# Band masks of an attention stage: from mask matmuls on the turned scores to selects on the exponentials

## The chip, the cores and the metric

The program runs on all 8 NeuronCores of one Trainium2 chip. Each core computes its own share, and nothing is exchanged between them. The metric is the device time in microseconds of the slowest core. The engines are named as the profile names them: PE (TensorE, with PEld for its weight loads), DVE (VectorE), ACT (ScalarE), POOL (GpSimd) and SP (SyncE, which here only issues DMAs).

## The reference, cut to what matters

The reference is two transformer-like layers on x of shape 4 x 1024 x 128. The stage that is changed is the attention of the first layer: 16 heads of 8 features, and for each query three softmaxes of its own, whose results are added and divided by 3:

```python
attn = einsum('bhnd,bhmd->bhnm', q, k) * scale
band = abs(idx[:, None] - idx[None, :]) <= 128
local_out  = softmax(where(band, attn, -inf)) @ v      # the band
topk_out   = softmax(q @ k[top 256 tokens of the head]) @ v[...]   # the chosen
global_out = softmax(q @ k[:64]) @ v[:64]              # the global keys
out = (local_out + topk_out + global_out) / 3
x = x + out @ Wo.T + bo + ...
```

With tiles of 128 tokens, a query tile t meets its own tile of keys in full, and of each neighbour tile (t-1 and t+1) a triangle: of tile t-1 the keys whose index in the tile is at least the query's, of tile t+1 those whose index is at most the query's.

## The kernel before, in words

The program is a row of stages, one after the other, with a barrier between them. The changed stage is `attend_local` (line 1101 on); in the profiled execution it takes from about 317 to 514 us of the 1653 us. It works in 32 *quads*: quad j is query tile t = j // 4 and four heads, q = j % 4. Tile t = 0 and t = 7 have one neighbour tile, the other six have two, so 24 quads have two neighbour blocks and 8 have one.

Each quad goes through two passes.

- *First pass*, `score`, for the maxima: the scores with queries on the partitions are built in PSUM (tiles a_psS), in three pairs of units (p = 0, 1, 2). The neighbour blocks get their band mask from two small matmuls per unit (`mask`, recorded on L1168, tables `masks` and `eye`) which add 0 or -1e30. DVE reduces each unit to negated maxima (`maxima`, L1372, L1375, L1377) in `nmax`.
- Every two quads, POOL's `split(k)` (L1425 to L1431) takes `nmax` apart into three bf16 parts; PE's `turn_rows(k)` (L1256) turns them; ACT's `rows_out(k)` (L1341) copies them to SBUF; and SP issues 8 DMAs (L1158), which write them as extra contraction rows into `qst`. So the second pass's matmuls give score minus maximum by themselves.
- *Second pass*, `turned_score`: the same scores turned, keys on the partitions (tiles a_psE), again three pairs of units. p = 0 and p = 1 are `main_unit` (chosen, global and own keys); p = 2 is `off_unit`, the neighbour blocks: two heads' neighbour blocks side by side in a unit, 512 columns with two neighbours and 256 with one. `off_unit` first puts the mask into PSUM (two matmuls per unit with table `masksT`, L1168), then adds the scores (L1172). ACT takes the exponentials of each unit into `prT` (L1329). r = 0 and r = 1 are the two halves of PE's rows, and their units are issued in turn, so that they run side by side.
- `weigh` (L1270, L1277) multiplies the exponentials with the values and accumulates in a_psO. Once per tile (four quads): ACT's `evacuate` (L1335), PE's `turn_back` (L1289), DVE's `normalize` (L1386, L1388), POOL's `add_kinds` (L1437, L1439, which writes `otok`), PE's `turn_tokens` (L1295, which waits for `otok`), ACT's `tokens_out` (L1345), PE's `project` (L1300, L1301), DVE's `add`.

The order on each engine is written out by hand, as one loop over i on each. Iteration i of PE is, with LAG = 4:

```python
for p in range(3):
    score(i, p)
    turned_score(i - LAG, p)
    if p == 1 and i % 2 == 0: turn_rows(i // 2 - 1)
    weigh(i - LAG - 1, p)
if (i - LAG - 5) % 4 == 0: turn_back(...)
if (i - LAG - 6) % 4 == 0: turn_tokens(...)
if (i - LAG - 7) % 4 == 0: project(...)
```

`turned_score(j, 0)` waits for the rows of its pair of quads, `half_ready(j // 2)`; that bites where j, and with it i, is even. POOL's iteration i is `split(i // 2 - 1)` where i is even, then `add_kinds` where (i - 10) % 4 == 0. So `add_kinds(t)` and the `turn_tokens(t)` that waits for it have the same i: 10, 14, ..., 38. ACT's iteration is `evacuate` or `tokens_out` if due, then the six exponentials with `rows_out` between the fourth and the fifth.

Below, an iteration with `add_kinds` is called an A iteration (i = 10, 14, ..., 38), the even iteration between two of them a B iteration.

Of the kernel before, what the change touches and what calls it, by code (L numbers as in the profile page):

```python
# [24 lines left out]
BF16 = mybir.dt.bfloat16  # L25
ACT = mybir.ActivationFunctionType
ALU = mybir.AluOpType
# [4 lines left out]
P = 128  # L32
# [767 lines left out]
SIDE = 64  # L800
# [301 lines left out]
def attend_local(nc, w, X, ident, qst, kst, vpad, ksel, vsel):  # L1102
# [3 lines left out]
    QUADS = TB * H // 4  # L1106
    UNITS = 6
    BANKS = 3
    LAG = 4
    GLOB_AT = 3 * P  # L1110
    with ExitStack() as ctx:
        m = Memory(nc, ctx, "a_")
        eye, identb = m.sb("eye", [P, 2, P], BF16), m.sb("identb", [P, P], BF16)
        masks, masksT = m.sb("masks", [P, 2, 2, P], BF16), m.sb("masksT", [P, 2, 4, P], BF16)
        wo, bo, ones = m.sb("wo", [P, D]), m.sb("bo", [1, D]), m.sb("ones", [1, P])
        kglob, vglob = m.sb("kglob", [P, H // 2, P], BF16), m.sb("vglob", [P, H, 32])
        nmax, rest = m.sb("nmax", [P, 2, 2, 4, KINDS]), m.sb("rest", [P, 2, 8 * KINDS])
# [1 line left out]
        rows = m.sb("rows", [8 * KINDS * SP3, 2, P], BF16)  # L1119
        prT = m.sb("prT", [P, 2, UNITS, 512])  # L1120
        osb, rz, on = m.sb("osb", [P, 512]), m.sb("rz", [P, H, KINDS]), m.sb("on", [P, H, KINDS, HD])
        two, otok, oT = m.sb("two", [P, H, HD]), m.sb("otok", [P, D]), m.sb("oT", [P, P])
# [1 line left out]
        psE = [m.ps(f"psE{j}", [P, 512]) for j in range(BANKS)]  # L1124
        psO, psM = m.ps("psO", [P, 512]), m.ps("psM", [P, 512])
        s = {n: m.sem(n) for n in """loaded const zeros glob_rows glob scores0 scores1 maxed high rest mid parts rows_ps rows_sb
            rows sums0 sums1 probs weighed o_sb back rz normed two otok oT_ps oT y added""".split()}
        block = ctx.enter_context(nc.Block())
        scores, sums = (s["scores0"], s["scores1"]), (s["sums0"], s["sums1"])

# [5 lines left out]
        def side(r, n=KR):  # L1136
            return slice(r * SIDE, r * SIDE + n)
# [4 lines left out]

        @block.sync
        def _(sp):
            for dst, name in ((eye, "eye_halves"), (identb, "identb"), (masks, "band_halves"), (masksT, "band_turned"),
                              (wo, "Awo"), (bo, "Abo")):
                sp.dma_start(dst[:], w[name]).then_inc(s["loaded"], 16)
            sp.wait_ge(s["zeros"], 2)
            for r in range(2):
                sp.dma_start(kglob[r * SIDE + KS:r * SIDE + KR, :, 0:NGLOB],  # L1150
                             w["global_rows"].broadcast_to([KINDS * SP3, H // 2, NGLOB])).then_inc(s["glob_rows"], 16)
            for k in range(QUADS // 2):
                t = k // 2
                sp.wait_ge(s["rows_sb"], k + 1)
                for l in range(8):
                    r, pair = l % 2, (k % 2) * 4 + l // 2
                    at = (r * 4 + l // 2) * KINDS * SP3
                    sp.dma_start(qst[r * SIDE + KS:r * SIDE + KR, pair, t * P:(t + 1) * P],  # L1158
                                 rows[at:at + KINDS * SP3, k % 2]).then_inc(s["rows"], 16)

        @block.tensor
        def _(pe):
            pe.wait_ge(s["loaded"], 6 * 16)
            pe.wait_ge(s["const"], 1)

            def mask(out, table, r, first):
                for half in range(2):
                    yield lambda half=half: pe.matmul(out, eye[side(r, SIDE), half], table(half), start=(first and half == 0),  # L1168
                                                      stop=False, skip_group_check=True)

            def mm(out, stationary, moving, start=False):
                return lambda: pe.matmul(out, stationary, moving, start=start, stop=True, skip_group_check=True)  # L1172
# [46 lines left out]
            def off_unit(j, p, r):  # L1219

                t, q, near = quad(j)
                ps = psE[(UNITS * j + 2 * p + r) % BANKS]
                off = [kb for kb in near if kb != t]
                which = slice(None) if len(off) == 2 else slice(int(off[0] > t), None, 2)
                yield from mask(ps[:, 0:2 * len(off) * P], lambda half: masksT[side(r, SIDE), half, which], r, True)
                for a in range(2):
                    pair = 2 * q + a
                    for b, kb in enumerate(off):
                        c = (a * len(off) + b) * P
                        yield mm(ps[:, c:c + P], kst[side(r), pair, kb * P:(kb + 1) * P], qst[side(r), pair, t * P:(t + 1) * P])  # L1230

            def turned_score(j, p):
                n = UNITS * j + 2 * p
# [25 lines left out]
            def weigh(j, p):  # L1259
                t, q, near = quad(j)  # L1260
                if p == 0:
                    pe.wait_ge(s["probs"], UNITS * (j + 1))
                    if q == 0 and t:
                        pe.wait_ge(s["o_sb"], t)
                off = [kb for kb in near if kb != t]
                main = [(0, lambda h: vsel[:, h, 0]), (1, lambda h: vsel[:, h, 1]), (2, lambda h: vglob[:, h]),
                        (3, lambda h: vpad[:, t, h])]
                for b, v in main[2 * p:2 * p + 2]:
                    for i in range(4):
                        pe.matmul(psO[32 * i:32 * i + 32, q * P:(q + 1) * P], v(4 * q + i),  # L1270
                                  prT[:, j % 2, i, b * P:(b + 1) * P], start=(b == 0), stop=False, skip_group_check=True)
                if p < 2:
                    return
                for b, kb in enumerate(off):
                    for i in range(4):
                        c = (i // 2 * len(off) + b) * P
                        d = pe.matmul(psO[32 * i:32 * i + 32, q * P:(q + 1) * P], vpad[:, kb, 4 * q + i],  # L1277
                                      prT[:, j % 2, 4 + i % 2, c:c + P], start=False, stop=(b == len(off) - 1),
                                      skip_group_check=True)
                d.then_inc(s["weighed"], 1)  # L1280
# [124 lines left out]
        @block.gpsimd  # L1405
        def _(pool):
            pool.memset(kglob[:], 0.0).then_inc(s["zeros"], 1)
            pool.memset(vglob[:], 0.0).then_inc(s["zeros"], 1)
            pool.wait_ge(s["zeros"], 2)
            for r in range(2):  # L1410
                pool.tensor_copy(kglob[side(r, KS), :, 0:NGLOB], kst[side(r, KS), :, 0:NGLOB]).then_inc(s["glob"], 1)
            pool.wait_ge(s["glob"], 2)
            pool.tensor_copy(vglob[0:NGLOB, :, GLOBAL * VK:(GLOBAL + 1) * VK], vpad[0:NGLOB, 0, :, 0:VK]).then_inc(s["glob"], 1)

            def split(k):

                flat = "p r h k -> p (r h k)"
                part = parts[:, k % 2].rearrange("p r h k n -> p (r h k) n")
                m_, r_ = nmax[:, k % 2].rearrange(flat), rest[:, 0]
                pool.wait_ge(s["maxed"], 2 * UNITS * (k + 1))  # L1420
                if k == 0:
                    pool.wait_ge(s["glob"], 3)
                if k >= 2:
                    pool.wait_ge(s["rows_ps"], k - 1)
                pool.tensor_copy(part[:, :, 0], m_).then_inc(s["high"], 1)  # L1425
                pool.wait_ge(s["high"], k + 1)
                pool.tensor_tensor(r_, m_, part[:, :, 0], ALU.subtract).then_inc(s["rest"], 1)
                pool.wait_ge(s["rest"], k + 1)
                pool.tensor_copy(part[:, :, 1], r_).then_inc(s["mid"], 1)
                pool.wait_ge(s["mid"], k + 1)  # L1430
                pool.tensor_tensor(part[:, :, 2], r_, part[:, :, 1], ALU.subtract).then_inc(s["parts"], 1)  # L1431

            def add_kinds(t):
                pool.wait_ge(s["normed"], t + 1)
                if t:
                    pool.wait_ge(s["oT_ps"], t)
                pool.tensor_tensor(two[:], on[:, :, 0], on[:, :, 1], ALU.add).then_inc(s["two"], 1)  # L1437
                pool.wait_ge(s["two"], t + 1)
                pool.tensor_tensor(otok[:].rearrange("p (h d) -> p h d", d=HD), two[:], on[:, :, 2], ALU.add)\  # L1439
                    .then_inc(s["otok"], 1)  # L1440

            for i in range(QUADS + LAG + 5):
                if i and i % 2 == 0 and i // 2 - 1 < QUADS // 2:
                    split(i // 2 - 1)
                if i >= LAG + 6 and (i - LAG - 6) % 4 == 0:
                    add_kinds((i - LAG - 6) // 4)

# [652 lines left out]
def constants(batch, half):  # L2100

    bf16 = np.dtype("bfloat16")
    c = {}
# [10 lines left out]
    base = (hd + 0.4 * WD) / (1.4 * WD)  # L2114
# [23 lines left out]

    halves = lambda a: np.tile(a.reshape((2, SIDE) + a.shape[1:]).swapaxes(0, 1), (2,) + (1,) * a.ndim)
    c["eye_halves"] = halves(c["identb"])  # L2140
    c["band_halves"], c["band_turned"] = halves(band), halves(np.tile(band[:, ::-1], (1, 2, 1)))
    kind = np.arange(KINDS * SP3) // SP3
    c["band_rows"] = np.tile((kind == BAND)[:, None, None], (1, 1, N)).astype(bf16)
    c["global_rows"] = np.tile((kind == GLOBAL)[:, None, None], (1, 1, NGLOB)).astype(bf16)
# [142 lines left out]
```

## Time and profile before

| | us |
|---|---|
| median of 3 runs | 1654.33 (1651.03 to 1689.5) |
| profiled execution, its own time | 1654.84 |
| span of its slowest core, core 7 | 1653.0 |
| span of the other cores | 1646.1 to 1652.1 |
| PE busy over the span | 1231.4 (74%) |
| DVE busy | 1147.1 (69%) |
| ACT busy | 843.4 (51%) |
| POOL busy | 723.1 (44%) |

All engines but PE are well below full over the whole span, but these are means over some ten stages with limits of their own. A change inside one stage is read from that stage alone: what each engine does there, and which wait ends last. The clock of a window is the share of TensorE's full 2.4 GHz that was granted, so 0.50 is 1.2 GHz. In a timeline row with a count (x4), the microseconds run from the first one's start to the last one's end; matmuls overlap, and the start of the next row says when PE's time moved on.

### The profile page before, as it was taken

What the parts mean: (1) busy time and instruction counts of PE and PEld (TensorE: products, weight loads), DVE (VectorE), ACT (ScalarE), POOL (GpSimd) and SP (SyncE); (2) the same over time, 40 slices, a digit from 0 to 9 for tenths busy, and PEclk for the clock granted to TensorE, in tenths of its full rate; (3) what the DMA queues carried; (4) which work ended last, traced back from release to release, by engine and by line L of the source; (5) the groups of instructions that cost most, each with busy time, mean ns of one, the idle gap of its engine ahead of it and who ended that gap; (6) DMA issues with size and microseconds to landing.
All of it is one profiled execution on the core that took longest, in us unless ns stands there. A gap on an engine that the chain in (4) does not pass through costs nothing. (4 is left out here: it accounts for less than half of the span.)

```text
span 1653.0 us, 35850 instructions; the slowest of 8 cores (1646.1 to 1653.0 us)
## 1 busy us (share of the span) xinstructions
PE 1231.4 (74%) x13217; PEld 864.2 (52%) x13217; DVE 1147.1 (69%) x2962; ACT 843.4 (51%) x2182; POOL 723.1 (44%) x966
## 2 busy tenths in 40 slices
PE   5334442779986623999937898898888888889886
PEld 3113331546655312666625666666666666666665
DVE  4559996767750844888727777777777777777773
ACT  1112221146663012777616676676766766767662
POOL 1223331001111020000029788787887787878770
PEclk9766665879996755999959999999999999999987
DMA  6140000000000006321150000200200200200000
GB/s 196 48 97 1 1 0 2 15 4 5 5 4 18 0 7 139 96 68 72 40 160 1 1 2 2 71 2 2 70 2 2 71 2 2 70 2 2 2 2 9
DMA packets 31289, 53.31 MB, mean 32 GB/s; under 512 B 8512, under 2 KB 23370, under 8 KB 30044
## 3 DMA queue, kind: packets, MB, share of 16 engines
q1 hardware_dynamic: 30156, 49.44, 10.2%
q10 hardware_dynamic: 960, 1.57, 0.5%
q8 instruction: 107, 1.75, 0.4%
q14 instruction: 66, 0.54, 0.1%
HBM read 46.57 MB, written 4.13 MB: 31 GB/s over the span
## 5 line engine op out<-in xcount | busy, mean ns | idle before, releaser
L562 ACT ACTIVATE w_pr<-w_psS,w_nmax,w_rn 128x96 f32<-128x96 f32 x480 | 200.7, 427 | 182.3 <-DVE w_nmax L643 181.9
L756 POOL TENSOR_TENSOR w_rn<-w_ssm,w_half 128x8 f32<-128x8 f32 x120 | 207.5, 1729 | 0.0
L396 PE MATMUL w_psQK<-w_wqkv,w_xsT 128*128 128x512 f32 x240 | 134.3, 643 | 16.5 <-DMA w_scales<-scales_dram 11.5
L625 DVE TENSOR_TENSOR w_tc<-w_psQK,w_rot 128x256 f32<-128x256 f32 x240 | 100.6, 419 | 54.6 <-ACT w_sq L540 54.6
L402 PE MATMUL w_psV<-w_wqkv,w_xsT 128*96 128x256 f32 x480 | 134.7, 407 | 0.0
L1329 ACT ACTIVATE a_prT<-a_psE 128x512 f32<-128x512 f32 (+1 forms) x192 | 100.9, 578 | 66.3 <-PE a_psE L1172 65.1
L402 PEld LDWEIGHTS w_psV<-w_wqkv,w_xsT 128*96 128x96 f32 x480 | 84.3, 176 | 81.3 <-issue 66.1
L629 DVE TENSOR_TENSOR w_tsn<-w_psQK,w_rot 128x128 f32<-128x128 f32 x480 | 114.9, 281 | 0.0
L739 POOL TENSOR_TENSOR w_pr<-w_pr,w_rz 128x384 f32<-128x384 f32 x120 | 99.2, 827 | 18.2 <-DVE w_rz L647 18.2
L1600 DVE CUSTOM_DVE_ANT_0 c_z<-c_ps,c_bt 128x1024 f32<-128x1024 f32 x80 | 97.1, 1215 | 14.1 <-DMA c_bt<-bias 14.0
L731 POOL MEMSET w_kT<- 128x5376 f32 x1 | 4.6, 4577 | 233.7 <-POOLq L73 233.7
L1574 ACT ACTIVATE c_pr<-c_z,c_nmax 128x1024 f32<-128x1024 f32 x80 | 91.3, 1141 | 26.3 <-DVE c_nmax L1600 26.0
L453 PE MATMUL w_psO<-w_prT,w_v 96*64 96x64 f32 x1920 | 83.0, 229 | 18.6 <-DVE XNW L701 18.0
L562 ACT ACTIVATION_READ_ACCUMULATOR w_pr<-w_psS,w_nmax,w_rn 128x1 f32 x480 | 95.2, 198 | 0.0
L540 ACT ACTIVATE w_sq<-w_psQK 128x512 f32<-128x512 f32 x120 | 71.9, 599 | 38.5 <-PE w_psQK L396 38.4
L1517 PE MATMUL c_ps<-ident,c_pr 128*128 128x128 f32 x640 | 90.4, 286 | 0.0
L1517 PEld LDWEIGHTS c_ps<-ident,c_pr 128*128 128x128 f32 x640 | 71.1, 144 | 35.0 <-issue 32.4
L647 DVE RECIPROCAL w_rz<-w_zs 128x4 f32<-128x4 f32 x120 | 21.0, 175 | 98.2 <-ACT w_pr L562 98.2
L453 PEld LDWEIGHTS w_psO<-w_prT,w_v 96*64 96x64 f32 x1920 | 67.1, 138 | 42.0 <-issue 41.2
L749 POOL TENSOR_TENSOR w_qk<-w_tc,w_tsn 128x256 f32<-128x256 f32 x120 | 87.0, 725 | 0.0
L751 POOL TENSOR_TENSOR w_kadd<-w_tc,w_tsn 128x256 f32<-128x256 f32 x120 | 87.0, 725 | 0.0
L1375 DVE TENSOR_REDUCE a_nmax<-a_psS 128x1 f32<-128x384 f32 (+1 forms) x128 | 63.8, 519 | 26.7 <-PE a_psS L1172 25.0
(334 smaller groups left out, 3254.7 us busy)
## 6 DMA issues: line engine op xcount, KB each, us to landing
c_bt<-bias SPq DMA_DIRECT2D x16, 768.0 KB
w_wqkv<-Wqkv_dram SPq DMA_DIRECT2D x6, 1536.0 KB
w_wo<-Wo_dram SPq DMA_DIRECT2D x6, 512.0 KB
V<-x_dram SPq DMA_DIRECT2D x4, 512.0 KB, 4.6
ln_w1T<-e_w1T_dram SPq DMA_DIRECT2D x1, 2048.0 KB
ln_w<-e_w_dram SPq DMA_DIRECT2D x1, 2048.0 KB
qst<-a_rows SPq DMA_DIRECT2D x128, 2.2 KB
w_w<-W_dram SPq DMA_DIRECT2D x6, 341.0 KB
```

Of the source, the lines that this page charges most:

```text
L396: pe.matmul(psQK[:], xsT[:, WIN + t * P:WIN + (t + 1) * P], wqkv[:, b, u, 0:2 * GW], start=True, stop=True)\
L402: mm = pe.matmul(psV[0:KW, p * GW:(p + 1) * GW], xsT[:, at:at + KW], wqkv[:, b, u, 2 * GW:3 * GW], start=True, stop=True, skip_group_check ...
L453: mm = pe.matmul(psO[h % 2 * WD:(h % 2 + 1) * WD, h // 2 * P + p * HALF:h // 2 * P + (p + 1) * HALF], v[:, n % VR, p, h * WD:(h + 1) * WD] ...
L562: e = act.activation(pr[:, n % PRR, h, :], psS[:, h % 2, h // 2 * KW:(h // 2 + 1) * KW], ACT.Exp, bias=nmax[:, n % 2, h:h + 1], scale=rn[: ...
L625: dve.tensor_tensor(tc[:, n % 2, j], qkv[:, j], rot[:, b, t:t + 1, j, 0, :].broadcast_to([P, GH, WD]), ALU.mult)
L629: r = dve.tensor_tensor(tsn[:, n % 2, j, :, a], qkv[:, j, :, z], rot[:, b, t:t + 1, j, 1, a].broadcast_to([P, GH, 32]), ALU.mult)
L739: pool.tensor_tensor(part_, part_, rz[:, n % PRR].rearrange("p (h a) -> p h a", a=1).broadcast_to([P, GH, KW]), ALU.mult).then_inc(s["scal ...
L756: pool.tensor_tensor(rn[:, n % RNR], ssm[:, n % 2], half[:], ALU.pow).then_inc(s["rinv"], 1)
L1329: act.activation(prT[:, j % 2, u, 0:width], psE[n % BANKS][:, 0:width], ACT.Exp).then_inc(s["probs"], 1)
L1517: mm = pe.transpose(psT[k][:, j * P:(j + 1) * P], pr[:, n % RING, c:c + P], ident[:])
L1574: act.activation(pr[:, i % RING], z[:, i % 2], ACT.Exp, bias=nmax[:, i % 2:i % 2 + 1], scale=-1.0)\
L1600: dve.tensor_tensor_reduce(z[:, i % 2], psS(i), bt[:, h % 2, c:c + N], -1.0, 3.0e38, ALU.add, ALU.min, nmax[:, i % 2:i % 2 + 1]).then_inc( ...
```

## The change

The masks of the second pass go: `off_unit` issues no mask matmuls, its first score matmul of a unit starts the accumulation, and the table `masksT` with its DMA is gone, so PE waits for five loads and not six at the start of the stage. The exponentials of the neighbour blocks are taken of unmasked scores. POOL gets `keep_band(j, r)`: it waits for the exponentials of unit 4 + r of quad j and runs one `affine_select` for each neighbour block (two per call in 24 quads, one in 8), over 128 partitions x 2 x 128 f32, in place in `prT`; it keeps what lies in the band by comparing partition and column index, and writes 0 elsewhere. In POOL's loop both calls of quad i - 4 stand behind `split` and ahead of `add_kinds`. PE's `weigh(j, 2)` waits for a new semaphore, `masked`. The first pass keeps its masks.

```diff
--- before.py
+++ after.py
@@ -1111,7 +1111,7 @@
     with ExitStack() as ctx:
         m = Memory(nc, ctx, "a_")
         eye, identb = m.sb("eye", [P, 2, P], BF16), m.sb("identb", [P, P], BF16)
-        masks, masksT = m.sb("masks", [P, 2, 2, P], BF16), m.sb("masksT", [P, 2, 4, P], BF16)
+        masks = m.sb("masks", [P, 2, 2, P], BF16)
         wo, bo, ones = m.sb("wo", [P, D]), m.sb("bo", [1, D]), m.sb("ones", [1, P])
         kglob, vglob = m.sb("kglob", [P, H // 2, P], BF16), m.sb("vglob", [P, H, 32])
         nmax, rest = m.sb("nmax", [P, 2, 2, 4, KINDS]), m.sb("rest", [P, 2, 8 * KINDS])
@@ -1124,7 +1124,7 @@
         psE = [m.ps(f"psE{j}", [P, 512]) for j in range(BANKS)]
         psO, psM = m.ps("psO", [P, 512]), m.ps("psM", [P, 512])
         s = {n: m.sem(n) for n in """loaded const zeros glob_rows glob scores0 scores1 maxed high rest mid parts rows_ps rows_sb
-            rows sums0 sums1 probs weighed o_sb back rz normed two otok oT_ps oT y added""".split()}
+            rows sums0 sums1 probs masked weighed o_sb back rz normed two otok oT_ps oT y added""".split()}
         block = ctx.enter_context(nc.Block())
         scores, sums = (s["scores0"], s["scores1"]), (s["sums0"], s["sums1"])
 
@@ -1142,7 +1142,7 @@
 
         @block.sync
         def _(sp):
-            for dst, name in ((eye, "eye_halves"), (identb, "identb"), (masks, "band_halves"), (masksT, "band_turned"),
+            for dst, name in ((eye, "eye_halves"), (identb, "identb"), (masks, "band_halves"),
                               (wo, "Awo"), (bo, "Abo")):
                 sp.dma_start(dst[:], w[name]).then_inc(s["loaded"], 16)
             sp.wait_ge(s["zeros"], 2)
@@ -1160,7 +1160,7 @@
 
         @block.tensor
         def _(pe):
-            pe.wait_ge(s["loaded"], 6 * 16)
+            pe.wait_ge(s["loaded"], 5 * 16)
             pe.wait_ge(s["const"], 1)
 
             def mask(out, table, r, first):
@@ -1221,13 +1221,12 @@
                 t, q, near = quad(j)
                 ps = psE[(UNITS * j + 2 * p + r) % BANKS]
                 off = [kb for kb in near if kb != t]
-                which = slice(None) if len(off) == 2 else slice(int(off[0] > t), None, 2)
-                yield from mask(ps[:, 0:2 * len(off) * P], lambda half: masksT[side(r, SIDE), half, which], r, True)
                 for a in range(2):
                     pair = 2 * q + a
                     for b, kb in enumerate(off):
                         c = (a * len(off) + b) * P
-                        yield mm(ps[:, c:c + P], kst[side(r), pair, kb * P:(kb + 1) * P], qst[side(r), pair, t * P:(t + 1) * P])
+                        yield mm(ps[:, c:c + P], kst[side(r), pair, kb * P:(kb + 1) * P], qst[side(r), pair, t * P:(t + 1) * P],
+                                 start=(c == 0))
 
             def turned_score(j, p):
                 n = UNITS * j + 2 * p
@@ -1271,6 +1270,7 @@
                                   prT[:, j % 2, i, b * P:(b + 1) * P], start=(b == 0), stop=False, skip_group_check=True)
                 if p < 2:
                     return
+                pe.wait_ge(s["masked"], 2 * (j + 1))
                 for b, kb in enumerate(off):
                     for i in range(4):
                         c = (i // 2 * len(off) + b) * P
@@ -1430,6 +1430,17 @@
                 pool.wait_ge(s["mid"], k + 1)
                 pool.tensor_tensor(part[:, :, 2], r_, part[:, :, 1], ALU.subtract).then_inc(s["parts"], 1)
 
+            def keep_band(j, r):
+
+                t, _, near = quad(j)
+                after = [int(kb > t) for kb in near if kb != t]
+                pool.wait_ge(s["probs"], UNITS * j + 4 + r + 1)
+                p_ = prT[:, j % 2, 4 + r, 0:2 * len(after) * P].rearrange("p (a b q) -> p a b q", a=2, b=len(after))
+                for b, later in enumerate(after):
+                    d = pool.affine_select(p_[:, :, b], p_[:, :, b], [[0, 2], [1 if later else -1, P]], ALU.is_ge, 0.0,
+                                           base=0, channel_multiplier=-1 if later else 1)
+                d.then_inc(s["masked"], 1)
+
             def add_kinds(t):
                 pool.wait_ge(s["normed"], t + 1)
                 if t:
@@ -1442,6 +1453,9 @@
             for i in range(QUADS + LAG + 5):
                 if i and i % 2 == 0 and i // 2 - 1 < QUADS // 2:
                     split(i // 2 - 1)
+                for r in range(2):
+                    if 0 <= i - LAG < QUADS:
+                        keep_band(i - LAG, r)
                 if i >= LAG + 6 and (i - LAG - 6) % 4 == 0:
                     add_kinds((i - LAG - 6) // 4)
 
@@ -2138,7 +2152,8 @@
 
     halves = lambda a: np.tile(a.reshape((2, SIDE) + a.shape[1:]).swapaxes(0, 1), (2,) + (1,) * a.ndim)
     c["eye_halves"] = halves(c["identb"])
-    c["band_halves"], c["band_turned"] = halves(band), halves(np.tile(band[:, ::-1], (1, 2, 1)))
+    c["band_halves"] = halves(band)
+
     kind = np.arange(KINDS * SP3) // SP3
     c["band_rows"] = np.tile((kind == BAND)[:, None, None], (1, 1, N)).astype(bf16)
     c["global_rows"] = np.tile((kind == GLOBAL)[:, None, None], (1, 1, NGLOB)).astype(bf16)
```

## Rows read from the trace of the kernel before

**Rows 1.** busy time by 20 us windows (PE, PEld, DVE, ACT, POOL busy, clock, DMA)

```profile
380.00:400.00 20.00, 19.14 (x397) 12.65 (x393) 15.63 (x36) 13.68 (x28) 2.76 (x10) 1.00 0.02 4
```

**Rows 2.** instructions and waits of tile a_psE

```profile
L1168 PE MATMUL a_psE<-a_masksT,a_eye x128: 267/375/631, 341.7 to 504.7; 64*128 64x512 bf16 x96, 64*128 64x256 bf16 x32
...
  DMA qst<-a_rows: 23.2, 18
```

**Rows 3.** PE timeline (start us, us, engine, line, what, idle before) of the stage

```profile
392.49 0.29 PE L1172 MATMUL a_psE<-qst,ksel 57*128 57x128 bf16 x4
...
393.73 0.39 PE L1172 MATMUL a_psS<-ksel,qst 48*128 48x256 bf16 x4 [0.27 <-DVE a_nmax L1377]
...
395.42 0.59 PE L1168 MATMUL a_psE<-a_masksT,a_eye 64*128 64x512 bf16 x4
395.86 0.39 PE L1172 MATMUL a_psE<-qst,kst 57*128 57x128 bf16 x8
...
396.75 0.33 PE L1295 MATMUL a_psM<-ident,a_otok 128*128 128x128 f32 x1
...
402.74 0.28 PE L1172 MATMUL a_psE<-qst,ksel 57*128 57x128 bf16 x4
...
404.30 0.25 PE L1256 MATMUL a_psM<-a_identb,a_parts 128*72 128x128 bf16 x1
...
454.78 0.29 PE L1172 MATMUL a_psE<-qst,ksel 57*128 57x128 bf16 x4
```

**Rows 4.** timeline of SP's DMA queue, two sets of row transfers

```profile
395.65 5.88 SPq L1158 DMA_DIRECT2D qst<-a_rows  x8
...
447.73 5.88 SPq L1158 DMA_DIRECT2D qst<-a_rows  x8
```

**Rows 5.** ACT timeline of the same stretch

```profile
395.35 0.27 ACT L1341 ACTIVATE a_rows<-a_psM 72x128 bf16<-72x128 f32 x1
...
396.28 1.08 ACT L1329 ACTIVATE a_prT<-a_psE 128x512 f32<-128x512 f32 x2 [0.66 <-PE a_psE L1172]
...
403.22 2.27 ACT L1329 ACTIVATE a_prT<-a_psE 128x512 f32<-128x512 f32 x4 [1.15 <-PE a_psE L1172]
...
405.38 0.27 ACT L1341 ACTIVATE a_rows<-a_psM 72x128 bf16<-72x128 f32 x1
```

**Rows 6.** POOL timeline of the same stretch

```profile
393.09 0.46 POOL L1437 TENSOR_TENSOR a_two<-a_on 128x128 f32<-128x128 f32 x1 [0.71 <-DVE a_on L1388]
...
401.41 0.22 POOL L1425 CAST a_parts<-a_nmax 128x24 bf16<-128x24 f32 x1 [7.33 <-DVE a_nmax L1375]
```

**Rows 7.** POOL instructions by shape (busy us, mean ns, idle before)

```profile
L1411 POOL COPY a_kglob<-kst 48x512 bf16<-48x512 bf16 x2 | 1.2, 607 | 0.1
...
L1413 POOL COPY a_vglob<-vpad 64x144 f32<-64x144 f32 x1 | 0.3, 300 | 0.1
...
L1789 POOL TENSOR_TENSOR m_prod<-m_qkv 128x512 f32<-128x512 f32 x8 | 32.7, 4087 | 45.5 <-DVE m_o L1879 37.4 <-ACT m_qkv L1731 8.0
```

**Rows 8.** PE timeline, the longest waits for row transfers

```profile
359.82 0.39 PE L1172 MATMUL a_psE<-qst,ksel 57*128 57x128 bf16 x4 [2.73 <-DMA qst<-a_rows]
...
424.66 0.29 PE L1172 MATMUL a_psE<-qst,ksel 57*128 57x128 bf16 x4 [0.78 <-DMA qst<-a_rows]
...
466.84 0.29 PE L1172 MATMUL a_psE<-qst,ksel 57*128 57x128 bf16 x4 [1.81 <-DMA qst<-a_rows]
```

**Rows 9.** windows after two of these waits (the 1.00 or 0.50 is the clock)

```profile
359.20:366.00 6.80, 6.18 (x79) 3.61 (x79) 2.31 (x4) 2.48 (x6) 0.00 (x0) 0.50 0.01 3
468.60:471.80 3.20, 3.20 (x46) 1.93 (x50) 1.62 (x4) 1.43 (x4) 0.00 (x0) 0.50 0.00 1
```

**Rows 10.** the stage's start: SP timeline, and the waits of 316 to 323 us

```profile
318.07 0.43 SPq L1147 DMA_DIRECT2D a_masksT<-band_turned_dram  x1
...
PE a_psS L1168 <- DMA a_bo<-Abo_dram: 5.4, 1, 5.4
```

**Rows 11.** PE timeline near the stage's end

```profile
501.80 0.48 PE L1295 MATMUL a_psM<-ident,a_otok 128*128 128x128 f32 x1
```

## Prediction

> **What bounds the kernel now.** I read the windows of the changed stage first. From 380 to 400 us PE is busy 19.14 of 20 us at the full clock, DVE 15.63, ACT 13.68, POOL 2.76 [rows 1]. By that view alone PE is the bound, POOL is nearly empty, and matmuls taken from PE are worth their whole time. The next view, who waited for whom on the tile of the turned scores, speaks against it: 18 times PE waited for the row transfers, 23.2 us in all [rows 2]. So I followed one set of transfers through four timelines. ACT's rows_out starts at 395.35 [rows 5]; SP issues its eight DMAs from 395.65 for 5.88 us, until 401.53 [rows 4]; PE's turned_score(j, 0), which waits for them, starts at 402.74 [rows 3], 1.21 us behind the last issue. The set of 447.73 ends at 453.61 and PE starts at 454.78, 1.17 us behind it [rows 3, 4]. From that start ACT needs four exponentials until the next rows_out: 402.74 to 405.38, 2.64 us [rows 3, 5]. The loop is 2.64 + 0.30 + 5.88 + 1.2 = 10.0 us, which is just what two quads take (392.49 to 402.74 is 10.25, with a DVE wait of 0.27 in it) [rows 3]. PE's work and this loop are equally long: the loop of row transfers is a second bound right behind the first, and it holds no mask matmul of the second pass.
>
> **The masks that go.** One unit pair's masks stand from 395.42 to 395.86, 0.44 us of PE [rows 3]. 24 quads have this size and 8 have half of it: 24 x 0.44 + 8 x 0.22 = 12.3 us at full clock; the tile's view has the 128 matmuls [rows 2]. Where the transfer loop sets the pace, that time only turns into a longer wait at turned_score(j, 0): about 0.9 us per two quads. It is gained where PE alone sets the pace: the two quads from 359.82 on, at half clock for most of it [rows 8, 9], some 1.3 us, and the last quads behind the last transfer, some 0.6 us. At the start PE waits for the loads, the last of them bo [rows 10]; with one DMA issue less ahead of it (0.43 us and the gap, 0.47) all starts 0.5 us earlier. Sum of the gains: 2.4 us.
>
> **The selects themselves.** No row shows a select. The nearest are POOL's one-input copies: 300 ns for 144 elements per partition, 607 for 512 [rows 7], which brackets 256 elements between 0.30 and 0.61 us. With about 0.05 us between two instructions I take T = 0.5 us for each, bounds 0.35 and 0.66, since a select does a little more than a copy. That is 2.0 us per quad on an engine with 2.8 of 20 us busy: POOL does not become the bound. weigh(j, 2), which waits for `masked`, comes a whole iteration later, about 4.7 us behind the unit; exponentials (1.1) and selects (2.0) fit. So the new wait costs nothing at its own place.
>
> *A page's rule.* The nearest other row of POOL is a two-input multiply at 4087 ns for 512 elements, 8 ns each [rows 7]; it bounds a badly built loop, and gives the rival "slow selects" below. The Trainium skill, GPSIMD Engine Reference, section "Elementwise — side-by-side cycle accounting", says that branching on data costs about 12 cycles per element; the page works its figures with a 1.2 GHz clock, so a select that branches would be an estimated 2.6 us and not 0.5. No run shows yet which kind affine_select is.
>
> **What the selects push back: the term that decides.** POOL works in order. In an A iteration add_kinds(t) ran at 393.09 and took some 1.0 us (two adds of 0.46) [rows 6], long before PE's turn_tokens(t) at 396.75 [rows 3], which needs its result at the end of the *same* iteration. After the change both keep_band calls stand ahead of add_kinds, and they wait for the exponentials of the unit pair that PE issues last in that iteration. So PE gets there and waits for ACT, four selects and two adds, with nothing else queued that it may do. Worked out on the iteration from 392.49:
> - The DVE wait of 0.27 at 393.73 lies behind normalize, which now comes earlier; I take it as gone. The unmasked scores then start at 395.42 - 0.27 = 395.15.
> - ACT followed their start by 0.42 (395.86 to 396.28) [rows 3, 5] and needs 0.60 for one exponential: POOL can start at 396.2. The second exponential is ready by 396.7, before its turn.
> - Four selects, 4T = 2.0: 398.2. Two adds, 1.0: 399.2. Signal: PE resumes at 399.25.
> - PE arrives at 396.75 - 0.44 - 0.27 = 396.05, and stands 3.2 us.
> - From turn_tokens to the next turned_score(j, 0) PE has 402.74 - 396.75 - 0.44 = 5.55 us of work: it gets there at 404.8 where it was 402.74. The transfers are long there, so nothing absorbs it, and the loop of 10.0 us starts again from the late point.
>
> Each A iteration with four selects costs 0.07 + 4T = 2.1 us (1.5 to 2.7). There are six (i = 10 to 30). In i = 34 there is one select per call and one neighbour: turn_tokens was at 501.80 [rows 11]; the same sum gives 1.6 us. i = 38 has no selects left. In the trace one transfer of these six windows came 0.78 late and one 1.81 (424.66, 466.84) [rows 8]; such delays hide as much of the loss, 2.6 us. Sum: 6 x 2.1 + 1.6 - 2.6 = 11.6 us.
>
> **The clock behind the stall.** PE stood 2.73 us before 359.82 and 1.81 us before 466.84 [rows 8]. After the first the granted clock was 0.50 (1.2 GHz) from 359.2 to 366.0, after the second from 468.6 to 471.8 [rows 9]: 3.4 and 1.6 us of PE work lost. A stall of 3.2 us is longer than both, and PE's path to the next turned_score(j, 0) is what sets the time there. I take the middle of the two, 2.5 us, six times 15.0; behind the last, with little work left, 1.0. Below: nothing, if the clock holds. Above: 3.4 each, 20.
>
> **The split.** In odd iterations the selects now stand ahead of the next split, which ran at 401.41 [rows 6]; turn_rows at 404.30 [rows 3] waits for its last part. Scores from 400.1, exponential ready at 401.2, selects until 403.2, split 1.15: 404.3, while ACT takes the rows only at 405.38. At T = 0.5 this costs nothing; at 0.66 some 0.4 us in each B iteration.
>
> **Sum.** -2.4 + 11.6 + 15.0 + 1.0 = +25.2 us on the profiled execution's 1654.84, which is 0.5 above the median, so they are the same for this purpose: 1680 us, +1.5%.
>
> **The rivals.**
> - *Clock holds.* The stalls come, but no half clock behind them: -2.4 + 11.6 = +9.2, 1664 us. For it: the shorter of the two stalls lost only 1.6 us. Against: the clock fell after both, and the new stall is longer than either.
> - *Masks pay in full, no stall* (the other side). One mechanism: PE is the bound in every quad, and POOL's selects end before PE reaches turn_tokens, so the 12.3 us and the 0.5 come off: 1642 us. For it: 19.14 of 20 us busy. Against: PE starts 1.21 and 1.17 us behind the last issue in the two sets, so it is the transfers that release it, and add_kinds cannot start before PE's last units of the iteration have gone through ACT. It decides only where selects and adds together take less than the 0.9 us that the missing masks open, which even T = 0.35 does not reach.
> - *Masks hidden, stall hidden.* Only the 2.4 us show: 1652 us. It needs the same order of POOL to be harmless; same evidence against it.
> - *Slow selects.* At 8 ns an element T is 2.1 us. An A iteration then costs 0.07 + 8.4 = 8.5 us, and in a B iteration split ends about 6 us late for turn_rows: 14.5 us per four quads, six times 87, and 6 for the ends: about 1748 us. For it: compare-and-keep may be a loop unlike a copy. Against: between POOL's two copies it is 0.8 ns for each further element [rows 7].
>
> **How the numbers follow.** Chances: stall with lost clock 0.58, clock holds 0.16, masks pay 0.04, all hidden 0.07, slow selects 0.10, between or elsewhere 0.05. The likeliest gives 1680. Its own range is 1671 (T = 0.35 and 1.6 us of clock each: 6 x 0.6 + 6 x 0.9 less) to 1692 (T = 0.66, 3.4 us each, split late: 6 x 0.6 + 6 x 0.9 + 6 x 0.4 more, and up to 1 for clock lost in the longer transfer waits). The range takes in "clock holds" below and slower T above: 1660 to 1704. A measurement tells about 2% from no change, 33 us here: slower by more is 1687.4, which the likeliest case passes in some 3 of 10 (0.18) and slow selects always (0.10), with a little of the rest: 0.30. Faster by over 2% needs more than all masks are worth: 0.02. Within: 0.68.
>
> **What would show it.** Right: PE waits at turn_tokens (L1295) for POOL's otok seven times, about 3 us each; a granted clock of 0.50 in windows behind them; add_kinds behind the selects in POOL's timeline; longer waits of PE for the row transfers ahead of A iterations; SP's sets of eight still 5.9 us. Wrong: turn_tokens without a wait; selects of 1 us or more; the stage (317 to 514 us) shorter than before by over 5 us; waits on `masked` in weigh.

## The result and the profile after

The changed kernel takes 1669.22 us (median of 4 runs) against 1654.67 before. The ratio is 1.0094, 95% interval 1.0068 to 1.0119: slower by 0.9%, some 15 us. Ratios here compare fast runs alone, since some executions of any kernel run at a lower clock on one die and take longer; one of the 4 before (1689.5 us) is left out by this. The changed stage carries all of it. From the first score matmul to the last add into X, mean of the 8 cores, it took 190.0 us before and takes 206.0 after. This length, called the stage, is what the experiments below compare.

The page of the profile after gives the span; the slowest core is core 1:

```profile
span 1668.6 us, 35706 instructions; the slowest of 8 cores (1652.6 to 1668.6 us)
```

Who waited for whom on PE of that core, from 335 to 520 us (us in total, times, longest us):

```profile
PE a_psM L1295 <- POOL a_otok L1450: 15.3, 6, 2.6
PE a_psE L1172 <- DMA qst<-a_rows: 13.6, 9, 3.0
```

The first of these waits is new. POOL's timeline shows where it comes from: the selects stand between the end of the exponentials and the two adds.

```profile
400.23 1.48 POOL L1440 TENSOR_SCALAR_AFFINE_SELECT a_prT<-a_prT 128x256 f32<-128x256 f32 x4 [3.05 <-ACT a_prT L1329]
401.68 0.45 POOL L1448 TENSOR_TENSOR a_two<-a_on 128x128 f32<-128x128 f32 x1
402.21 0.45 POOL L1450 TENSOR_TENSOR a_otok<-a_two,a_on 128x128 f32<-128x128 f32 x1
```

The adds had 2.7 us to spare before [rows 3, 6]; now POOL's otok ends at 402.66, and PE, in its timeline, resumes right behind it:

```profile
396.52 0.29 PE L1172 MATMUL a_psE<-qst,ksel 57*128 57x128 bf16 x4 [0.92 <-DMA qst<-a_rows]
...
402.72 0.33 PE L1295 MATMUL a_psM<-ident,a_otok 128*128 128x128 f32 x1 [2.62 <-POOL a_otok L1450]
...
408.27 0.28 PE L1172 MATMUL a_psE<-qst,ksel 57*128 57x128 bf16 x4
...
418.28 0.29 PE L1172 MATMUL a_psE<-qst,ksel 57*128 57x128 bf16 x4 [0.92 <-DMA qst<-a_rows]
```

Read it as a sum. From the resumed turn_tokens to the next turned_score(j, 0) PE has 408.27 - 402.72 = 5.55 us of work, as forecast. The missing masks are there too: PE waits 0.92 us for the row transfers ahead of an A iteration, where it hardly waited before. From one A iteration to the next it is 21.76 us; before, four quads took 20.23 where no transfer came late (382.51 to 402.74, its end in [rows 3]). One select takes (the tile's view: min/median/max ns)

```profile
L1440 POOL TENSOR_SCALAR_AFFINE_SELECT a_prT<-a_prT x112: 404/406/416, 345.1 to 525.4; 128x256 f32<-128x256 f32 x112
```

and four in a row 1.48 us, so T is 0.36. The forecast 0.07 + 4T then is 1.5, just what this stretch shows. In others the clock fell as well. Windows behind six of the stalls (the same columns as [rows 9], the clock third from the end):

```profile
378.60:385.20 6.60, 6.60 (x93) 4.09 (x93) 3.57 (x8) 2.89 (x6) 0.00 (x0) 0.55 0.02 4
402.70:408.00 5.30, 5.17 (x101) 3.55 (x103) 3.71 (x9) 3.54 (x7) 0.81 (x3) 1.00 0.02 5
424.50:431.00 6.50, 6.50 (x101) 4.29 (x103) 3.79 (x9) 3.54 (x7) 0.81 (x3) 0.74 0.02 4
449.60:456.00 6.40, 6.40 (x85) 4.02 (x89) 3.36 (x8) 2.68 (x6) 0.00 (x0) 0.50 0.02 4
474.00:480.00 6.00, 5.99 (x77) 3.72 (x77) 2.94 (x7) 2.45 (x5) 0.00 (x0) 0.50 0.02 5
499.00:505.00 6.00, 6.00 (x99) 3.94 (x101) 3.19 (x8) 3.54 (x7) 1.07 (x3) 0.72 0.02 4
```

The first five of these stalls are 2.62 us each, the sixth 2.18; a seventh, 1.67, follows. Behind them the clock stayed full once, fell for a part of the window twice, and was at 1.2 GHz for all or nearly all of it three times.

### The profile page after: what moved, and what is told of

It is laid out like the page before. It is cut to its first block and busy times, and to the rows that moved or that the text cites. A ratio compares the mean times of both kernels' runs of the same rounds, so it can differ in the third digit from the quotient of the medians.

```text
span 1668.6 us, 35706 instructions; the slowest of 8 cores (1652.6 to 1668.6 us)
## 1 busy us (share of the span) xinstructions
PE 1223.1 (73%) x13089; PEld 859.0 (51%) x13089; DVE 1148.1 (69%) x2962; ACT 843.1 (51%) x2182; POOL 763.7 (46%) x1078
## 5 line engine op out<-in xcount | busy, mean ns | idle before, releaser
L396 PE MATMUL w_psQK<-w_wqkv,w_xsT 128*128 128x512 f32 x240 | 134.3, 643 | 16.8 <-DMA w_scales<-scales_dram 12.1
L1614 DVE CUSTOM_DVE_ANT_0 c_z<-c_ps,c_bt 128x1024 f32<-128x1024 f32 x80 | 97.0, 1213 | 13.7 <-DMA c_bt<-bias 13.6
L1440 POOL TENSOR_SCALAR_AFFINE_SELECT a_prT<-a_prT 128x256 f32<-128x256 f32 x112 | 41.7, 406 | 121.2 <-ACT a_prT L1329 121.2
```

Source lines behind the costliest of these rows:

```text
L396: pe.matmul(psQK[:], xsT[:, WIN + t * P:WIN + (t + 1) * P], wqkv[:, b, u, 0:2 * GW], start=True, stop=True)\
L1614: dve.tensor_tensor_reduce(z[:, i % 2], psS(i), bt[:, h % 2, c:c + N], -1.0, 3.0e38, ALU.add, ALU.min, nmax[:, i % 2:i % 2 + 1]).then_inc( ...
```

## The experiments

The table has all of them. The stage and the two columns behind it are means over the cores, in us. "otok" and "transfers" are PE's waits on tile otok and on the row transfers, without those of its weight loads (PEld), which mostly stand beside them in the same time. The last column takes both from the stage, so it holds PE's work, its smaller waits and what a lower clock adds.

| kernel | time, us | ratio to before (95%) | stage | otok | transfers | rest |
|---|---|---|---|---|---|---|
| before | 1652.2 to 1654.7 | | 190.0 | 2.2 | 10.5 | 177.3 |
| the change | 1669.2 | 1.0094 (1.0068 to 1.0119) | 206.0 | 19.4 | 12.3 | 174.3 |
| adds first | 1651.4 | 1.0004 (0.9975 to 1.0033) | 188.6 | 2.2 | 16.2 | 170.2 |
| no masks, no selects | 1649.4 | 0.9985 (0.9966 to 1.0004) | 185.7 | 2.2 | 17.2 | 166.3 |
| masks and selects | 1676.9 | 1.0164 (1.0124 to 1.0203) | 214.5 | 19.7 | 8.2 | 186.6 |
| PE filled | 1663.9 | 1.0068 (1.0044 to 1.0091) | 199.9 | 4.8 | 13.6 | 181.5 |
| before, two transfers | 1639.4 | 0.9909 (0.9888 to 0.9931) | 174.6 | 2.2 | 0 | 172.4 |
| adds first, two transfers | 1629.4 | 0.9858 (0.9844 to 0.9873) | 166.8 | 2.2 | 0 | 164.6 |
| the change, two transfers | 1657.5 | 1.0032 (1.0016 to 1.0049) | 195.8 | 19.8 | 0 | 176.0 |
| selects doubled | 1706.7 | 1.0325 (1.0307 to 1.0343) | 241.4 | 29.4 | 6.7 | 205.3 |
| two transfers, no masks, no selects | 1624.3 | 0.9860 (0.9794 to 0.9926) | 164.3 | 2.2 | 0 | 162.1 |

**Adds first.** The order of POOL's loop alone.

```diff
+                if i >= LAG + 6 and (i - LAG - 6) % 4 == 0:
+                    add_kinds((i - LAG - 6) // 4)
                 for r in range(2):
                     if 0 <= i - LAG < QUADS:
                         keep_band(i - LAG, r)
-                if i >= LAG + 6 and (i - LAG - 6) % 4 == 0:
-                    add_kinds((i - LAG - 6) // 4)
```

> The changed kernel, but POOL's add_kinds stands ahead of the two keep_band calls of its iteration; nothing else moves. By the stage is meant, here and below, the time from the first score matmul to the last add into X, mean of the 8 cores: 190.0 us before, 206.0 after the change. My theory (the adds queued behind the selects cost it all, the transfer loop hides the masks): no wait of PE for otok, stage 187.5, time 1652. Rival, masks pay in full once the order is right: stage 178, time 1642. Rival, the selects or the wait on masked themselves cost: the stage stays near 206 and the time at 1669.

The stall is gone: 17.4 us of stage come back, and the whole is no different from before. POOL's timeline on core 4: the adds run at once behind the split, the selects later, and PE's turn_tokens finds otok ready.

```profile
387.33 0.45 POOL L1448 TENSOR_TENSOR a_two<-a_on 128x128 f32<-128x128 f32 x1
387.86 0.46 POOL L1450 TENSOR_TENSOR a_otok<-a_two,a_on 128x128 f32<-128x128 f32 x1
390.33 1.48 POOL L1440 TENSOR_SCALAR_AFFINE_SELECT a_prT<-a_prT 128x256 f32<-128x256 f32 x4 [2.02 <-ACT a_prT L1329]
```

```profile
390.13 0.33 PE L1295 MATMUL a_psM<-ident,a_otok 128*128 128x128 f32 x1
...
396.90 0.28 PE L1172 MATMUL a_psE<-qst,ksel 57*128 57x128 bf16 x4 [1.05 <-DMA qst<-a_rows]
```

The lower row is where the masks' time went: a wait for the transfers of 1.05 us. Over the cores these waits grew from 10.5 to 16.2 us, by 5.7. Two cores had a clock over the stage of 0.76 and 0.77 in this execution (0.85 to 0.89 on the others). On cores 4 to 7 alone the waits grew from 9.8 to 18.1, by 8.2, and the stage fell by 2.0: so the larger part of the 12.3 us of mask matmuls, but not all, became waiting.

**No masks, no selects.**

```diff
-                for r in range(2):
-                    if 0 <= i - LAG < QUADS:
-                        keep_band(i - LAG, r)
...
-                pe.wait_ge(s["masked"], 2 * (j + 1))
```

> The changed kernel without keep_band and without the wait on masked: the neighbour blocks are then not masked in the second pass, which part of the computation is left out. This is what the missing masks are worth with nothing in their place. My theory: within 1 us of the kernel with the adds first, stage 187.5, time 1652, since PE's 12.3 us become longer waits for the row transfers (23 us per core before, some 33 now). Rival, masks pay in full: 1642. Rival, selects cost something beyond the order: this kernel is faster than the one with the adds first by over 2 us.

This kernel computes no band mask in the second pass, so it only prices the masks. With nothing in their place they are worth 4.3 us of stage, not 12.3, and PE's waits for the transfers grow by 6.7 us, from 10.5 to 17.2. The 23 and 33 us in the expectation count PE and PEld together. The pace shows how near the two bounds were, on core 4 at full clock:

```profile
388.57 0.29 PE L1172 MATMUL a_psE<-qst,ksel 57*128 57x128 bf16 x4 [0.82 <-DMA qst<-a_rows]
...
398.39 0.28 PE L1172 MATMUL a_psE<-qst,ksel 57*128 57x128 bf16 x4 [0.59 <-DMA qst<-a_rows]
...
408.22 0.29 PE L1172 MATMUL a_psE<-qst,ksel 57*128 57x128 bf16 x4 [0.82 <-DMA qst<-a_rows]
```

Four quads take 19.65 us where they took 20.23, and PE waits for the rows in every pair. The transfer loop thus is 9.8 us long, just under PE's 10.1.

The stage lies 2.9 us below the kernel with the adds first. With a clock of 0.86 to 0.89 here, part of the 2.9 is the clock; on cores 4 to 7 alone it is 2.2. That is just over the 2 us from which the rival (the selects cost something beyond the order) was to hold: a cost of some 2 us is not ruled out.

**Masks and selects.**

```diff
+                yield from mask(ps[:, 0:2 * len(off) * P], lambda half: masksT[side(r, SIDE), half, which], r, True)
```

> The changed kernel with the mask matmuls and their table put back, the selects kept in the same order. My theory: the masks count only where PE is on the path: at the start, once ahead of each stall and once behind it, so some 0.9 us for each of six A iterations and 2 for the ends: 7 us above the changed kernel, 1676, stage 213. Rival, every mask counts: 12.5 above, 1682. Rival, the masks are hidden everywhere: 1669 to 1670.

8.5 us of stage above the change, forecast 7; 1676.9 us against 1676. The profiled execution took 1689.5 us, the longest of six, so the stage may stand a little high. PE's waits for the transfers fall from 12.3 to 8.2, so they hide a part of the masks. That the rest is paid behind the stalls, where PE is the path, fits but was not shown separately.

**PE filled.**

```diff
             def turn_tokens(t):
+                if 0 < t < 7:
+                    pe.wait_ge(s["normed"], t + 1)
+                    pe.wait_ge(s["rows_sb"], min(2 * t + 5, QUADS // 2))
+                    for _ in range(44):
+                        pe.matmul(psM[:, 3 * P:4 * P], identb[:], identb[:], start=True, stop=True, skip_group_check=True)
                 pe.wait_ge(s["otok"], t + 1)
```

> The changed kernel, with 44 extra 128-column bf16 matmuls (some 2.5 us at full clock) on PE in the six stalls ahead of turn_tokens, into a part of psM that nobody reads then. The stall stays as long, but PE is not idle in it. My theory, that the lower clock behind the stalls is a good part of the loss: the clock stays at 1.00 behind the stalls, and the time falls by 6 to 10 us, to 1661, stage 198. Rival, the clock is not what costs: 1669 as the changed kernel, or a little more.

More work on PE, and the stage is 6.1 us shorter (the time 5.3, where 6 to 10 were expected). The clock over the stage is 0.89, against 0.83 in the change. The windows of core 2 have the full clock from 400 us to 500:

```profile
400.00:420.00 20.00, 18.55 (x391) 13.05 (x389) 14.91 (x33) 12.73 (x26) 7.96 (x25) 1.00 0.02 4
420.00:440.00 20.00, 18.57 (x392) 13.36 (x390) 14.57 (x33) 12.34 (x26) 8.55 (x26) 1.00 0.02 5
440.00:460.00 20.00, 19.23 (x399) 13.73 (x399) 14.28 (x32) 13.50 (x28) 7.34 (x22) 1.00 0.02 5
```

So the clock's part of the change's loss is at least 6.1 of 16.0 us: the first of the seven stalls has no filler and may still have its own. The filler is in "rest" here.

**Two transfers instead of eight.** First in the kernel before, then with the adds first, then in the change.

```diff
-                for l in range(8):
-                    r, pair = l % 2, (k % 2) * 4 + l // 2
-                    at = (r * 4 + l // 2) * KINDS * SP3
-                    sp.dma_start(qst[r * SIDE + KS:r * SIDE + KR, pair, t * P:(t + 1) * P],
-                                 rows[at:at + KINDS * SP3, k % 2]).then_inc(s["rows"], 16)
+                n = KINDS * SP3
+                for r in range(2):
+                    sp.dma_start(qst[r * SIDE + KS:r * SIDE + KR, (k % 2) * 4:(k % 2) * 4 + 4, t * P:(t + 1) * P],
+                                 rows[r * 4 * n:(r + 1) * 4 * n, k % 2]).then_inc(s["rows"], 16)
```

`parts` is laid out as (r, kind, part, head) for it, so that a half's 36 rows are in the order of the target.

> The kernel before, but the extra rows of a pair of quads go in two DMAs of 36 rows and not in eight of 9 (the parts are laid out so that a half's four pairs lie in one DMA); all else, masks too, as before. This takes the second bound away. My theory: issuing falls from 5.9 to about 1.5 us, the loop of row transfers from 10.0 to 5.6 us, PE's waits for rows (22 us) go but for the first, and PE is the bound: stage 190 to 170, time 1633. Rival, the loop is not set by the issuing but by how long the rows travel: stage 186 to 190, time 1650.

> The kernel with the adds ahead of the selects, and with two row transfers and not eight. My theory: with the loop of transfers out of the way the masks' 12.3 us of PE are worth their time: stage 12 us below the kernel before with two transfers, 158, time 1621. Rival, another bound lies right behind (DVE has 15.7 of 20 us, the selects delay the split): stage 3 to 8 below it only, 162 to 167, time 1626 to 1630.

> The changed kernel (adds behind the selects) with two row transfers. My theory: the stall at turn_tokens does not come from the transfers, so it stays at 2.6 us seven times and costs its time in full, with lost clock behind it: 18 to 26 us above the kernel with the adds first and two transfers, stage 176 to 184, time 1640 to 1647. Rival, PE has time in hand once the transfers are quick: under 8 us above it.

SP's queue in the kernel with the adds first: two issues in 1.59 us, where eight took 5.88 [rows 4].

```profile
390.06 1.59 SPq L1157 DMA_DIRECT2D qst<-a_rows  x2
```

No core waits for rows any more, and the kernel before gets 15.4 us of stage shorter (forecast 20). Its steady pace did not change: from 381.74 to 401.98, two pairs of quads, it is 20.24 us, as before. So in that stretch PE's own work set the pace, as it did before, and what went is the rest. In means over the cores, PE's 10.5 us of waits for rows are gone; its busy time fell from 162.1 to 155.1 us, with a clock over the stage of 0.93 and not 0.89; and its waits for DVE's maxima grew by 1.7. In this kernel the masks are worth 7.8 us (174.6 to 166.8), not 12.3: that is inside the rival's 3 to 8. And the stall costs 29.0 us (195.8 against 166.8), where 18 to 26 were forecast: PE's wait for otok is 17.6 us longer, and its busy time grew by 12.1 us at a clock of 0.85 and not 0.92. With eight transfers the waits for rows took up 3.9 us of it (16.2 to 12.3); no such wait is left here. The kernel with adds first and two transfers is the fastest of those that compute everything, 1.4% below before.

**Two transfers, no masks, no selects.** The two edits above together.

> Two row transfers, no mask matmuls in the second pass and no selects either (the neighbour blocks stay unmasked there, that part is left out). With two transfers the missing masks were worth 7.8 us of the stage (174.6 to 166.8), not the 12.3 of PE time that they are. Theory one, PE is no longer alone the bound (waits between PE and DVE): this kernel stands within 1 us of the one with the selects, stage 166. Theory two, the selects or the split behind them take the missing 4.5 us: stage 162 to 163, time 1625.

The stage is 164.3, between the two. (The interval is wide because one of the four runs took 1638.2 us.) Of the missing 4.5 us the selects, or the split behind them, take 2.5. A part of that shows as PE's waits for the split's parts, 1.0 us per core in the kernel with the adds first and none here:

```profile
PE a_psM L1254 <- POOL a_parts L1429: 1.0, 2, 0.7
```

Of the other 2.0, some 0.9 are PE's waits for DVE's maxima, 11.1 us per core in the kernel before with two transfers and 12.0 here. The cause of the rest stays open.

**Selects doubled.**

```diff
+                if j or r:
+                    pool.wait_ge(s["masked"], 2 * j + r)
+                for b, later in enumerate(after):
+                    pool.affine_select(spare[:, b], p_[:, :, b], [[0, 2], [1 if later else -1, P]], ALU.is_ge, 0.0,
+                                       base=0, channel_multiplier=-1 if later else 1)
```

> The changed kernel with every select run twice, the first time into a spare tile, so POOL's selects take 2.9 us per quad and not 1.4. My theory, each A iteration is late by 0.07 us and the selects: the stall grows from 2.6 to 4.0 us, 1.4 us more in six iterations and 0.7 in the last, 9.3 us, and the split behind them gets late in odd iterations for up to 4 more: stage 215 to 220, time 1679 to 1684. Rival, the stall is set by something other than the selects: within 3 us of the changed kernel.

The wait for otok grew by 10.0 us, where 9.3 were forecast, but the stage by 35.4: a miss. PE's timeline on core 4 shows a second stall, turn_rows waiting for the split, in 12 of the 16 pairs of quads:

```profile
404.83 0.25 PE L1256 MATMUL a_psM<-a_identb,a_parts 128*72 128x128 bf16 x1 [1.36 <-POOL a_parts L1432]
...
412.18 0.47 PE L1296 MATMUL a_psM<-ident,a_otok 128*128 128x128 f32 x1 [3.79 <-POOL a_otok L1456]
```

There PE waited 17.8 us for the parts. These idle times bring clock losses of their own (0.74 in the windows of 380 to 420 us). I had given the split 4 us and the clock none.

## Why the prediction was right, and where its terms were not

Direction and mechanism held. 1680 was forecast, in 1660 to 1704; 1669.2 came: +15 and not +25. One reading ahead of the sum was wrong. "18 times PE waited, 23.2 us in all" adds the waits of PE and of its weight loads, which stand in the same time. In the profile before, who waited for the row transfers:

```profile
  PEld a_psE L1172: 12.5, 10
  PE a_psE L1172: 10.7, 8
```

PE alone waited 8 times, 10.7 us. Nor do the rows show a wait of PE at 402.74 and 454.78, the two starts that the forecast put down to the transfers [rows 3]. Step by step:

- *The second bound behind PE.* Held: without masks and selects PE's waits for transfers grew by 6.7 us and the stage fell by only 4.3. Its evidence was weaker than the forecast took it to be, by the misread waits above; it is the experiments that show the second bound. Undersized: the masks' gain, 2.4 us with 0.5 at the start ahead of the stage. So 1.9 stand against the 4.3. I had found the two places where PE alone sets the pace, but between them the pace also rises, by 0.6 us per four quads, from PE's 20.23 to the loop's 19.65. That further gain is not had in the change, whose four quads take 21.76.
- *The selects.* T was taken as 0.5, the upper half of the bracket 0.35 to 0.66; it is 0.36. This alone is 6 x 0.56 + 0.3 = 3.7 us too many. The nearest row was the copy, and a select costs like one. The Trainium skill, GPSIMD Engine Reference, section "Elementwise — side-by-side cycle accounting", says that branching on data costs some 12 cycles per element. The trace does not show such a loop here, for which the forecast had estimated 2.6 us: 256 elements in 0.41 us are 1.6 ns each, fixed part included.
- *The adds behind the selects.* Held, the whole chain: seven stalls, 2.62 us where the forecast's 3.2 less 4 x 0.14 gives 2.6, 5.55 us of work behind, 1.5 us per A iteration where the clock held. The order alone makes the difference (adds first: 17.4 us back).
- *The clock behind the stall.* Right in kind, too large: 16.0 us forecast, 6.1 us shown by filling six of the seven stalls. I charged every stall with the mean of two past ones. One of the six windows shows no fall at all, two only a part.
- *Delays of transfers hide part of the loss*, 2.6 us: this term failed, as far as the sums can show. Without the clock the stage is 199.9 - 190.0 = 9.9 us longer. The forecast's terms give -1.9 for the masks' gain in the stage and, with T at 0.36, 6 x 1.5 + 1.3 = 10.4 for the stalls: 8.5 without the 2.6, 5.9 with them. That 9.9 lies near the forecast's own 9.7 is luck: two errors of opposite sign, T too large and this.
- *The split.* Held at this T: over the stage PE waits for the parts 0.5 us per core. It is near the edge, as the doubled selects show.
- *Masks pay in full* and *masks hidden, stall hidden* fell with the stalls; *slow selects* with T (its terms add up to 1745, not 1748); *clock holds* (1664) is what filling PE gives, 1663.9, and not what the change does.

As measured, the stage's 16.0 us are -4.3 for the masks, +6.1 for the clock, and 14.2 that remain for the stalls. Counted from the kernel without masks and selects, where four quads take 19.65 us, an A iteration costs 21.76 - 19.65 = 2.1 us, six times 12.7, and the last stall the rest: that fits. The 6.1 are a lower bound, so some of the 14.2 may be clock too.

## What to carry to other kernels

Work given to an idle engine is priced by what is queued behind it there. POOL was 14% busy (in the 20 us of [rows 1]) and a select cost 0.41 us, yet two small adds behind it held PE for 2.6 us, because selects wait for the end of the iteration and the adds had been due in the middle. Before removing work from the busiest engine, measure the loop next to it: here removing 12.3 us of matmuls paid 4.3 at the most, as PE waited 6.7 us longer for the transfers, and 7.8 once these were merged. And read whose wait a line counts: PE and PEld can stand in the same time, and their sum is not time lost.

## What was not expected of the hardware

- `affine_select` on POOL over 128 x 256 f32 costs 0.41 us, 0.36 from one to the next, and within 3% in all 112.
- Two DMAs of 36 rows issue in 1.59 us, some 0.8 each, hardly more than one of 9 rows (5.88 / 8 = 0.74): the cost was in the number of DMAs.
- 44 needless matmuls in each of six waits of PE made the stage 6.1 us shorter; the granted clock over it was 0.89 and not 0.83.
- Stalls of equal length (2.62 us) were followed by a clock of 1.00 in one case and 0.50 in others.
